# A graph layer's preparation in a new form: other load order, marks from edge values, weights split on GpSimd, type table in 16 pieces

### Which function is being tuned?

```python
def rgcn_layer(x, src, dst, edge_type, W, root, bias):
    out = x @ root + bias
    for r in range(16):
        mask = (edge_type == r)
        s = segment_sum(x[src] * mask[:, None], dst, num_segments=N)
        cnt = segment_sum(mask, dst, num_segments=N)
        h = s / maximum(cnt, 1)[:, None]                 # mean over the edges of type r
        out += einsum('nbi,bio->nbo', h.reshape(N, 64, 4), W[r]).reshape(N, 256)
    return out

h = relu(rgcn_layer(x, src, dst, edge_type, W1, root1, bias1))
y = layernorm(x + rgcn_layer(h, src, dst, edge_type, W2, root2, bias2))
```

### Which lines change?

- The segment rows load first, `dst` on SyncE's queue and types on ScalarE's; four groups of x load next, most constants later.
- The marks for the carries: in place of two more scans and two reductions, each row is compared with the `dst` just outside its segment (`edge_f`). `same` and `oh` become bf16.
- The weights are split on GpSimd, both layers before GpSimd takes the low parts of x. `xg`, `zg` and `xt` get memory of their own, so the first groups no longer wait for the scans' memory to be free.
- The sums over types go through four PSUM banks piece by piece, copied by ScalarE.
- The type table is made on VectorE in 16 pieces of 1600 columns: one before the first step, the others at the end of steps 0 to 14, each loaded by SyncE in the step.
- The four surplus chunks are paired with the last four groups.

```diff
-A_PRO = 8
+PAIRED = NCH - (NG + 1)
+SINGLE = NCH - 2 * PAIRED
+A_PRO = 16
-TROW = 640
+TYPE_PIECES = 16
+TROW = SLOTS // TYPE_PIECES
+SUM_BANKS = (1, 4, 5, 6)
...
 # SyncE (in this order)
+            for s in range(SEG): dseg loads
+            ident, root1, root2, bias_row                          # ld_const
+            def type_load(k):
+                if k:
+                    sp.wait_ge(onehot_ready, k)
+                sp.dma_start(trow[:, :], typ_slots.rearrange("c (o p) -> o (c p)", o=1)[
+                    0:1, k * TROW:(k + 1) * TROW].broadcast_to([96, TROW])).then_inc(ld_trow, 16)
+            def step(g, ns):
+                before, g4 = g.plus(-1), g.plus(4)
+                if g.i is None and 0 < g.at and g.at + 1 < TYPE_PIECES:
+                    type_load(g.at + 1)
+                for n in ns:
+                    if n.at > 0:
+                        agg_store(n.plus(-1))
+                    src_store(n)
+                if g.at > 0:
+                    y_store(before, size(before))
+                if not past(g4):
+                    x_load(g4, size(g4))
+            for u in range(4):
+                x_load(Idx(u))
+            w1, then tri, iota, ppos, anti, sel, first_carry, b1_cols      # ld_w, ld_late
+            type_load(0)
+            ends_trip()
+            carry_trip()
+            second_weights()
+            lin_pads()
+            type_load(1)
+            lin_store(0)
+            lin_store(1)
+            lin_load()
             fill of node_slot
...
 # GpSimd
+            def split_w(layer):
+                pool.wait_ge(w_zeroed, 1)
+                pool.wait_ge(ld_w, 48 * (layer + 1))
+                w_link(nc.gpsimd.tensor_copy(wcat[0:16, layer, :], wf[0:16, :]))
+                for k in (1, 2):
+                    p = slice(32 * k, 32 * k + 16)
+                    w_link(nc.gpsimd.tensor_copy(wcat[p, layer, :], wf[p, :]))
+                    for _ in range(k - 1):
+                        w_link(nc.gpsimd.tensor_tensor(wf[p, :], wf[p, :], wcat[p, layer, :], ALU.subtract))
+                        w_link(nc.gpsimd.tensor_copy(wcat[p, layer, :], wf[p, :]))
+                    w_link(nc.gpsimd.tensor_tensor(wf[p, :], wf[p, :], wcat[p, layer, :], ALU.subtract))
+                    w_link(nc.gpsimd.tensor_copy(wcat[p, layer, :], wf[p, :]))
-            for k in range(TROWS):
-                pool.wait_ge(ld_trow[k % 2], 16 * (k // 2 + 1))
-                nc.gpsimd.tensor_scalar(onehot[:, k * TROW:(k + 1) * TROW], trow[:, k % 2, :], rel_sb[0:96, 1:2],
-                                        None, ALU.is_equal).then_inc(onehot_ready, 1)
+            split_w(0)
+            split_w(1)
+            for k in range(2):
+                low_x(Idx(k), 0)
+                low_x(Idx(k), 1)
...
 # VectorE
+            def add_carry(k, counts):
+                dve.wait_ge(carry_in, 16)
+                link(nc.vector.tensor_scalar(spread, dseg[:, 1:SL + 1], edge_f[:, k:k + 1], carry[:, k:k + 1],
+                                             ALU.is_equal, ALU.mult))
+                nc.vector.tensor_tensor(counts[:, :], counts[:, :], spread, ALU.add).then_inc(scan_ready, 1)
+            def mark_types(k):
+                dve.wait_ge(ld_trow, 16 * (k + 1))
+                nc.vector.tensor_scalar(onehot[:, k * TROW:(k + 1) * TROW], trow[:, :], rel_sb[0:96, 1:2],
+                                        None, ALU.is_equal).then_inc(onehot_ready, 1)
+            def step(g, ns):
...
+                moments(g, size(g))
+                if g.i is None and g.at + 1 < TYPE_PIECES:
+                    mark_types(g.at + 1)
+                if not past_chunks(ns[-1].plus(1)):
+                    suffix_matrix(ea, ns[-1].plus(1))
+                scales(g, size(g))
+            mark_runs()
+            scan_forward()
+            scan_backward()
+            split_roots()
+            scan_carries()
+            mark_types(0)
+            add_carry(0, fwd)
+            add_carry(1, bwd)
+            join_counts()
             low_h(Idx(0), 0)
             low_h(Idx(0), 1)
+            tables()
...
 # TensorE
             transpose_x(Idx(1), 0)
             transpose_x(Idx(1), 1)
+            pe.wait_ge(roots_ready, 1)
             layer1(Idx(0), 0)
             layer1(Idx(0), 1)
+            for p in range(PIECES):
+                sum_rows(p)
             transpose_x(Idx(2), 0)
             transpose_x(Idx(2), 1)
+            for p in range(PIECES, 2 * PIECES):
+                sum_rows(p)
+            turn_counts()
+            pe.wait_ge(tables_ready, 1)
+            pe.wait_ge(onehot_ready, 1)
+            pe.wait_ge(w_ready, 2)
             slot_weights(ea, 0, Idx(0))
             layer2(Idx(0), 0)
             phase_a(step)(pe)
```

More of the change, by code:

```diff
@@ L62 @@
 AX = mybir.AxisListType
+WORK = 9 * EP + 4 * SL
 class Idx:
@@ L187, in program @@
         carve = carver()
[L188 to L197, removed]
-        carve = carver()
-        xg = carve(4, 4 * D).rearrange("p b (j d) -> p b j d", j=4)
-        zg = carve(2, 4, D)
-        xt = carve(2, G)
+        dseg, tseg, bwd = carve(SL + 2).bitcast(I32), carve(SL).bitcast(I32), carve(SL)
+        fwd = tseg.bitcast(F32)
+        half = (SL + 2) // 2
+        oh, same = carve(half).bitcast(BF16)[:, 0:SL], carve(half)
+        spread = work[:, 3 * SL + 2 + half:4 * SL + 2 + half]
+        same = same.bitcast(BF16)[:, 0:SL + 1]
+        sums = (spread[0:SEG, :], bwd[0:SEG, :])
+        carve = carver()
+        e_cols = carve(3 * EP).bitcast(I32).rearrange("p (k c) -> p k c", k=3)
+        rank_int = carve(EP).bitcast(I32)
+        e_dst, e_at, e_rel, part, rank = (carve(EP) for _ in range(5))
+        d_row, along_row, before, less = carve(SL).bitcast(I32), carve(SL), carve(SL), carve(SL)
+        carve = carver()
         xe = carve(4, D)
@@ L280, in _ @@
         def _(sp):
[L281 to L293, removed]
             for s in range(SEG):
@@ L303, in _ @@
[L303 to L339, removed]
+            for dst_ap, src_ap in ((ident_sb[:, :], ident),
+                                   (root1_sb[:, :, :], root1.rearrange("(k p) n -> p k n", p=P)),
+                                   (root2_sb[:, :, :], root2.rearrange("(k p) n -> p k n", p=P)),
+                                   (bias_row[:, :], b2.rearrange("l d -> (l d)").rearrange(
+                                       "(o k) -> o k", o=1).broadcast_to([2, 2 * D]))):
+                sp.dma_start(dst_ap, src_ap).then_inc(ld_const, 16)
@@ L370, in step @@
                     x_load(g4, size(g4))
-            sp.wait_ge(last_onehot, 1)
             for u in range(4):
                 x_load(Idx(u))
+            sp.wait_ge(w_zeroed, 1)
+            for k in range(3):
+                sp.dma_start(wf[32 * k:32 * k + 16, :], w1).then_inc(ld_w, 16)
+            for dst_ap, src_ap in ((tri_sb[:, :], tri), (iota_sb[:, :], iota), (ppos_sb[:, :], ppos),
+                                   (anti_sb[:, :], anti), (sel_sb[:, :], sel), (first_carry[1:2, 0, :], b2[0:1, :]),
+                                   (first_carry[1:2, 1, :], b2[1:2, :])):
+                sp.dma_start(dst_ap, src_ap).then_inc(ld_late, 16)
@@ new lines, in _, with ends_trip @@
+            for j in range(2):
+                sp.dma_start(b1_cols[:, j:j + 1],
+                             b2[0:1, j * P:(j + 1) * P].rearrange("o k -> k o")).then_inc(ld_late, 16)
+            sp.wait_ge(typ_copied, 16)
+            sp.wait_ge(order_ready, 1)
+            type_load(0)
+            def ends_trip():
+                sp.wait_ge(ends_ready, 1)
+                sp.dma_start(seg_ends, ends[:, :]).then_inc(ends_out, 16)
+                sp.wait_ge(ends_out, 16)
+                sp.dma_start(ends_r[:, :, :], seg_ends.rearrange("(s r) q -> r s q", r=R)).then_inc(ends_in, 16)
@@ new lines, in carry_trip, with second_weights @@
+            def carry_trip():
+                sp.wait_ge(carry_ready, 1)
+                sp.dma_start(seg_carry.rearrange("(s r) q -> r s q", r=R), carry_r[:, :, :]).then_inc(carry_out, 16)
+                sp.wait_ge(carry_out, 16)
+                sp.dma_start(carry[:, :], seg_carry).then_inc(carry_in, 16)
+            def second_weights():
+                sp.wait_ge(w_ready, 1)
+                for k in range(3):
+                    sp.dma_start(wf[32 * k:32 * k + 16, :], w2).then_inc(ld_w, 16)
@@ new lines, in lin_pads, with lin_store, lin_load @@
+            def lin_pads():
+                for t in range(2):
+                    lin = (lin_len, lin_count)[t]
+                    sp.dma_start(lin[E:LIN].rearrange("(o k) -> o k", o=1), pad_one).then_inc(lin_out, 16)
+            def lin_store(t):
+                sp.wait_ge(rows_copied, PIECES * (t + 1))
+                lin = (lin_len, lin_count)[t]
+                sp.dma_start(lin[0:E].rearrange("(s k) -> s k", s=SEG), sums[t]).then_inc(lin_out, 16)
+            def lin_load():
+                sp.wait_ge(lin_out, 64)
```

(246 more changed lines are left out.)

241 lines of the change are left out of this document (95 added, 146 removed).

### Where does the old version spend its time?

One profiled execution on the slowest core, in us unless ns is written; L12 is line 12 of the kernel. 1 busy time (PEld: TensorE's weight loads), 2 busy tenths in 40 slices (PEclk: granted clock), 3 DMA queues, 4 the chain that ended last, 5 costly groups with the idle time before them and its releaser, 6 DMA issues.

```text
span 2688.5 us, 54276 instructions
## 1 busy us (share of the span) xinstructions
PE 2433.9 (91%) x14252; PEld 2012.4 (75%) x14252; DVE 2367.3 (88%) x5422; ACT 1785.8 (66%) x3948; POOL 1814.1 (67%) x1630
## 2 busy tenths in 40 slices
PE   0239999999999999999999999889999999999997
PEld 0028888888887878888888888677777777777775
DVE  4939999999998889999999999879999999999998
ACT  0029989989898889899998998634444444444443
POOL 2757777777776667777777777666666666666664
PEclk9969999999999999999999999999999999999999
DMA  5335666666666766666666566454444444444442
GB/s 86 92 103 181 186 185 186 188 181 184 188 185 174 169 172 186 183 183 191 181 185 185 184 189 183 145 143 139 136 138 135 137 136 134 133 131 130 122 116 58
DMA packets 231419, 419.78 MB, mean 156 GB/s; under 512 B 48884, under 2 KB 153460, under 8 KB 231004
## 3 DMA queue, kind: packets, MB, share of 16 engines
q1 hardware_dynamic: 176588, 315.35, 34.5%
q0 software_dynamic: 51200, 94.10, 18.5%
q10 hardware_dynamic: 3584, 9.83, 1.3%
HBM read 248.41 MB, written 181.85 MB: 160 GB/s over the span
## 4 chain that ended last, share of the span: by engine, by line
PE 32%; issue 28%; DVE 20%; ACT 10%; DMA 4%; POOL 3%; DVEq 2%; SPq 0%; ACTq 0%; POOLq 0%
PE psum L1035 10%; PE psum L1051 10%; DVE st_d L868 5%; ACT work L591 4%; PE psum L1019 3%; DVE st_e L985 3%; ACT xt_hi L575 3%; POOL onehot L459 3%; DVE work L908 2%; PE psum L1062 2%; DMA trow<-typ_slots 2%; PE psum L1045 2%; DVE work L895 2%; ACT work L574 2%; PE psum L1073 2%
## 5 line engine op out<-in xcount | busy, mean ns | idle before, releaser
L487 POOL TENSOR_TENSOR xt_lo<-work,xt_hi 128x512 fp32r<-128x512 f32 x392 | 502.0, 1300 | 303.2 <-ACT xt_hi L575 303.2
L908 DVE SCALAR_TENSOR_TENSOR work<-work,psum 128x1024 f32<-128x1024 f32 x400 | 486.3, 1216 | 10.9 <-issue 10.8
L914 DVE TENSOR_REDUCE work<-work 128x256 f32<-128x1024 f32 x400 | 486.3, 1216 | 7.0
L1051 PE MATMUL psum<-root_lo,ht_hi 128*128 128x256 f32 x1568 | 436.0, 278 | 0.0
L1051 PE MATMUL psum<-root_hi,ht_hi 128*128 128x256 f32 x1568 | 436.0, 278 | 0.0
L1051 PE MATMUL psum<-root_hi,ht_lo 128*128 128x256 f32 x1568 | 435.9, 278 | 0.0
L591 ACT ACTIVATE work<-work,nb_d,rs_d 128x256 f32<-128x256 f32 (+1 forms) x784 | 410.2, 614 | 1.3 <-DVE nb_d L887 1.3
L1155 PE MATMUL psum<-root_sb,work 128*128 128x256 f32 x1600 | 380.3, 381 | 0.8 <-ACT work L666 0.8
L474 POOL DMA_INDIRECT work<-agg,slot_ix x200 | 204.3, 1021 | 195.3 <-DVE work L959 186.0
L857 DVE TENSOR_TENSOR work<-psum,work 128x512 f32<-128x512 f32 x392 | 270.0, 689 | 67.0 <-PE psum L1051 41.3
L847 DVE SCALAR_TENSOR_TENSOR ht_lo<-psum,ht_hi 128x512 fp32r<-128x512 f32 x392 | 267.8, 683 | 56.5 <-ACT ht_hi L563 47.0
(11 more groups left out here) (124 smaller groups left out, 5339.0 us busy)
## 6 DMA issues: line engine op xcount, KB each, us to landing
work<-in_x SPq DMA_DIRECT2D x195, 512.0 KB, 5.8
out_y<-work SPq DMA_DIRECT2D x195, 512.0 KB
src_rows<-work SPq DMA_DIRECT2D x200, 128.0 KB, 4.0
agg<-work SPq DMA_DIRECT2D x200, 128.0 KB
work<-src_rows SPq DMA_DIRECT2D x200, 128.0 KB, 2.1
work<-agg SPq DMA_DIRECT2D x200, 128.0 KB, 2.0
trow<-typ_slots ACTq DMA_DIRECT2D x31, 240.0 KB, 3.0
work<-in_x,src_sb POOLq DMA_INDIRECT x200, 5.6
```

The source lines that it names most:

```text
L487: nc.gpsimd.tensor_tensor(xt_lo[:, b, k, 0:4 * m], xt[:, k, 0:4 * m], xt_hi[:, b, k, 0:4 * m].bitcast(F32), ALU.subtract).then_inc(xt_spli ...
L908: nc.vector.scalar_tensor_tensor(out_ap, four, scalar, w_ap, op, ALU.mult).then_inc(e.prod, 1)
L914: nc.vector.tensor_reduce(msg[:, b, :].rearrange("p (b o) -> p o b", o=4), prod[:, b, :].rearrange("p (o b i) -> p o b i", o=4, i=4), AX.X ...
L1051: last = nc.tensor.matmul(psum[0:m, ZB, a * D:(a + 1) * D], part[:, j, t * m:(t + 1) * m], root[:, j, :], start=False, stop=(a == 1 and j ...
```

### What were the times without the change?

| what | value |
|---|---|
| time, median of 3 | 2679.16 us |
| the profiled execution's own time / its span | 2690.3 us / 2688.5 us |
| busy share PE / DVE / ACT / POOL | 91% / 88% / 66% / 67% |
| segment rows all landed, first mark on VectorE | 37.12 us |
| first group's addition of x on VectorE | 191.05 us |
| a step of phase A (the same addition, at 215.58 and 223.37 us) | 7.79 us |
| VectorE busy between 300 and 600 us | 275.83 us |
| share of the DMA engines between 300 and 600 us | 0.62 |
| last chunk's sum of phase A begins / first addition of phase B | 1742.33 / 1760.18 us |

### What was expected?

The prediction took GpSimd's one-hot type table loop to bound the kernel between the loads and the first group. 46 us gained at the start, less 20 us given back in the first steps, made 26 us: 2653 us, range 2630 to 2676.

### Did it help?

Faster: a run takes 1.4% less time than it did.

The changed kernel takes 2642.55 us (median of 4 runs, 2640.34 to 2644.84) against 2680.14 us (median of 4 runs, 2675.87 to 2681.4): ratio 0.9863, 95% interval 0.9846 to 0.988. That is 37.6 us less.

What follows compares the result with a forecast made beforehand.

Steps and rivals of the forecast that it cites:

- The start: Loads to first group: first addition of x near 145 us instead of 191, 46 us gained.
- two chains: Before the first group: VectorE's counts joined near 95 us; GpSimd's 18 weight operations ready near 110 us, sums waiting for GpSimd.
- the stretch beside VectorE: GpSimd's weight operations, 36 to 50 us in all, take two to four times as long wherever VectorE streams.
- two rounds of 8.28 us: Sums of counts, after GpSimd's weights and split of x: two rounds at 8.28 us each, as before.
- The trip through memory and the tables: Between the sums of counts and the first addition of x: about 13 us.
- The step that failed: First steps: fifteen compares on VectorE, about 0.9 us each, plus row loads cost 1.3 us a step, 20 us given back.
- The pairing: Last chunks, paired: should bring about nothing, since VectorE is as busy as before.
- The feared other side: Early steps wait for row loads, 11 us not 7.8, 48 us lost; GpSimd's split 20 us later; 2700 us; slower 0.09.

### Why was the prediction right in kind and too small in size?

**The main cause.** The time fell because GpSimd's one-hot type table left the path to the first group. In the kernel before that loop kept GpSimd until 174 us and the first addition came at 191.05 us. With the table alone moved into the first steps and all else as before, the first addition came at 159.77 us and the kernel was 1.1% faster (ratio 0.9893, 0.987 to 0.9915); the whole change has its first addition at 141.24 us and the ratio 0.9863 (0.9846 to 0.988). So the table, moved first, is 31.3 of the 49.8 us by which the start came earlier; what the other parts bring without it was not run.

**The start: predicted 145 us, measured 141.24.** The prediction named two chains, VectorE's counts near 95 us and GpSimd's weights near 110 us, and held that the sums would wait for GpSimd. VectorE joined the counts at 99.21 us, GpSimd was done with the weights at 105.6 us, and the sums began at 113.39 us, behind layer 1 of group 0. That GpSimd was the bound was shown by taking the low parts of x ahead of the second split: the first addition came at 126.92 us, 14.3 us earlier.

That the forecast came so near is in part luck, since its errors cancelled. An operation on the weights alone was put at 2 to 3 us, and a cast took 1.03 and a subtraction 2.11 us; the stretch beside VectorE was put at two to four times, and one cast took 7.43 us beside a scan. So the 18 operations took 53.2 us in all, and they ended 4.4 us before the 110 us of the forecast. From the weights to the sums (low parts of x, layer 1 of group 0) it took 7.8 us and from the tables to the addition 4.1 us, for neither of which the prediction gave a size: its terms, 110 us, two rounds of 8.28 us and 13 us, add up to 139.6 and not to 145. The trip through memory and the tables, without the way to the addition, took 11.9 us (125.18 to 137.12) where 13 were forecast. The two rounds of sums took 5.42 and 5.41 us where 8.28 us each was taken over from before. In the kernel before TensorE had been without work for 5.27 us ahead of the second round, and its granted clock was 0.50 (1.2 GHz) up to 130 us; in the changed kernel both rounds stand right behind layer 1 of group 0 and ran at 1.00 (2.4 GHz).

The Trainium skill, page "SBUF — State Buffer", section "SBUF: two separate sides", states that a VectorE operation with two SBUF inputs and a GpSimd operation that reads SBUF contend for a shared pair of ports, that the one which starts first holds it for its whole instruction, and that the other one blocks fully. The trace agrees: of the two GpSimd casts that ran beside VectorE's two scans, which have two inputs in SBUF and began first, each ended 0.83 us after its scan (50.13 against 49.30, 57.48 against 56.65), a little less than the 1.03 us that a cast takes alone, as if it had waited for the scan's end.

**The other parts of the start: 18.5 us.** Of this, 5.5 us are count tables that end earlier (142.57 with the table alone moved, 137.12 with the whole change), and 13.1 us are the way from the tables to the first addition, 4.12 us instead of 17.20, since x was transposed and split, and layer 1 of group 0 done, before the tables and not behind them. These two numbers are read from the traces; the parts that make them up (earlier loads, marks by edge values, sums in four banks) were not run one by one.

**The step that failed: 20 us given back in the first steps.** The prediction charged 1.3 us to each of 15 steps: 0.9 us for the compare, with 0.6 us of it free, and the rest, about 1 us, for row loads that join a busy set of DMA engines. Measured were 4.23 us in all: steps of 8.01 us instead of 7.79. The compare was sized nearly right, 1.02 us, and VectorE's free time took up all but some 0.2 us of it. The loads were the error. With 15 of the 16 loads left out and the compares kept, the steps stayed at 8.01 to 8.02 us and only 0.54 us of the 15 steps went, although the loads had raised the DMA share from 0.58 to 0.87. A load landed in 5.3 us, inside the 8 us before its compare, and no compare waited for one. So a load, which had a step's time to land, cost 0.04 us a step; the prediction added transfers as if they stood on the path.

**The pairing: predicted nothing, measured a loss of 4.9 us.** That VectorE has the same work was true and not enough. The second chunk's carry waits on ScalarE behind the group's moments (3.32 us in the second paired step), and the next group's layer 1 waits on TensorE behind that chunk's sum. With the pairing undone the end of phase A took 63.10 us, as in the kernel before (63.11), against 67.97 us.

**The sum.** 49.8 - 4.2 - 4.9 = 40.7 us by stages against 37.6 us (about 32 to 41 by the ratio's interval) by the medians. The forecast of 26 us had the start nearly right (46) and gave back 20 where it was 9. The feared other side, steps of 11 us that wait for their rows, did not come: the longest early step in the profile, group 0's own, took 9.10 us against 8.71 before.

### What carries over to other kernels?

A table that is needed piece by piece, and whose making holds up the first step, can be made inside the steps by an engine with a little free time; its price here was the engine's work less its free time in a step, and the loads, with a whole step to land, added 0.5 us in 15 steps at a DMA share of 0.87. When one serial loop leaves the start, look at once at what the program's order puts in its place: here four operations in front of a split, not behind it, brought the first addition forward by another 14.3 us. Do not count merged steps as neutral because the busy time is equal: here the merged work added a hand-over between engines inside the step and cost 4.9 us.

### What did the runs show of the hardware that was not expected?

Every execution lost time in the same stretch of phase A, about groups 83 to 97, where VectorE waited for the stores of y from two groups before. The waits of VectorE in 750 to 1000 us (who waited for what: us in total, times, longest) in the kernel before:

```profile
DVE work L857 <- DMA out_y<-work: 19.6, 14, 3.9
```

in the changed kernel:

```profile
DVE zg L791 <- DMA out_y<-zg: 10.4, 6, 3.1
```

and in the changed kernel without the row loads:

```profile
DVE zg L788 <- DMA out_y<-zg: 20.9, 8, 8.9
```

In the other three executions it was 11.7 to 13.4 us. Its cause was not tried and stays open; it is one reason why two profiled spans, here 47.1 us apart, differ by more than the medians' 37.6 us.

Also, loading the segment rows from two queues moved no more than one queue had: 121 GB/s between 3 and 28 us with the DMA share at 1.02, against 116 GB/s between 14 and 37 us with 1.00 before. The first mark came 8.9 us earlier (28.21 against 37.12 us); the first row load was issued at 0.75 us instead of 6.91, with no constants ahead of it.
